# An attention and mixture-of-experts kernel: output projection one step later, gate product in a bank of its own, compression at the end of a step, expert choice in the next round

**Profiler page.** One profiled execution on the slowest core, in us unless ns is written; L12 is line 12 of the kernel. 1 busy time (PEld: TensorE's weight loads), 2 busy tenths in 40 slices (PEclk: granted clock), 3 DMA queues, 4 the chain that ended last, 5 costly groups with the idle time before them and its releaser, 6 DMA issues.

```text
span 1161.9 us, 23466 instructions
## 1 busy us (share of the span) xinstructions
PE 910.1 (78%) x6186; PEld 808.2 (70%) x6186; DVE 834.4 (72%) x2036; ACT 680.4 (59%) x1282; POOL 686.5 (59%) x936
## 2 busy tenths in 40 slices
PE   4888788688764399999999999999999999910000
PEld 4666676576653299999999999999999999910000
DVE  3367777677685688787878787878787877527775
ACT  0267767666776266666666666666666666514343
POOL 0145756655667436666666666666666666436554
PEclk9899998898898599999999999999999999965555
DMA  8358668758596389999999999999999999689999
GB/s 296 109 200 304 238 229 309 259 196 312 194 324 244 108 264 280 272 282 273 284 275 281 274 280 275 278 274 285 275 280 275 279 271 289 128 215 405 407 407 351
DMA packets 123960, 313.17 MB, mean 270 GB/s; under 512 B 21776, under 2 KB 22928, under 8 KB 114704
## 3 DMA queue, kind: packets, MB, share of 16 engines
q1 hardware_dynamic: 95248, 241.40, 59.7%
q0 software_dynamic: 28672, 71.32, 25.9%
HBM read 208.28 MB, written 104.40 MB: 269 GB/s over the span
## 4 chain that ended last, share of the span: by engine, by line
PE 63%; POOL 10%; DVE 10%; issue 5%; DMA 5%; ACT 3%; SPq 2%; POOLq 0%; DVEq 0%; ACTq 0%
PE bank L665 32%; PE bank L681 15%; PE bank L641 5%; PE bank L573 2%; POOL before_all L1263 2%; PE bank L602 2%; PE bank L527 2%; DMA out<-x_sb 2%; ACT x_sb L1176 2%; DMA w_gu<-running_sum_odd 2%; DVE oT L785 2%; POOL f_shift L1326 2%; POOL c_rstd L1217 1%; POOL f_rstd L1323 1%; DVE l_left L855 1%
## 5 line engine op out<-in xcount | busy, mean ns | idle before, releaser
L665 PE MATMUL bank<-xgT_lo,gu_hi 128*128 128x256 f32 x1024 | 296.4, 289 | 0.0
L665 PE MATMUL bank<-xgT_hi,gu_lo 128*128 128x256 f32 x1024 | 290.7, 284 | 0.0
L665 PE MATMUL bank<-xgT_hi,gu_hi 128*128 128x256 f32 x1024 | 290.6, 284 | 0.0
L665 PEld LDWEIGHTS bank<-xgT_lo,gu_hi 128*128 128x128 f32 x1024 | 197.0, 192 | 5.4
L665 PEld LDWEIGHTS bank<-xgT_hi,gu_lo 128*128 128x128 f32 x1024 | 197.5, 193 | 2.4
L665 PEld LDWEIGHTS bank<-xgT_hi,gu_hi 128*128 128x128 f32 x1024 | 197.1, 192 | 0.0
L1275 POOL DMA_INDIRECT xg<-token_table,rows_get x128 | 140.7, 1099 | 70.9 <-issue 42.7
L1107 ACT CAST xgT_hi<-bank 128x512 fp32r<-128x512 f32 x128 | 69.0, 589 | 187.8 <-PE bank L641 187.8
L926 DVE TENSOR_TENSOR gu_lo<-w_gu,gu_hi 128x2048 fp32r<-128x2048 f32 x64 | 146.8, 2293 | 37.2 <-ACT gu_hi L1113 30.7
L1285 POOL DMA_INDIRECT running_sum_odd<-x_sb,rows_put x64 | 122.5, 1915 | 41.6 <-issue 31.6
L1113 ACT CAST gu_hi<-w_gu 128x2048 fp32r<-128x2048 f32 x64 | 122.7, 1917 | 0.0
(11 more groups left out here) (163 smaller groups left out, 2142.9 us busy)
## 6 DMA issues: line engine op xcount, KB each, us to landing
w_gu<-w_experts SPq DMA_DIRECT2D x64, 1024.0 KB, 6.1
w_dn<-w_experts SPq DMA_DIRECT2D x64, 512.0 KB, 6.9
xT_sb<-xT SPq DMA_DIRECT2D x8, 2048.0 KB, 10.3
x_sb<-x SPq DMA_DIRECT2D x64, 256.0 KB, 3.7
running_sum_odd<-zero_rows SPq DMA_DIRECT2D x16, 1024.0 KB, 5.3
token_table<-x_sb SPq DMA_DIRECT2D x64, 256.0 KB, 2.1
running_sum<-x_sb SPq DMA_DIRECT2D x64, 256.0 KB, 2.6
x_sb<-running_sum SPq DMA_DIRECT2D x32, 512.0 KB, 7.8
```

What stands on the lines that cost most here:

```text
L665: last = nc.tensor.matmul(bank[2 + 4 * r + u][:, CAP * f:CAP * (f + 1)], w[:, r, at:at + P], t[:, r, k, :], start=(k == 0 and i == 0), sto ...
```

**Starting point.**

| | us |
|---|---|
| median of 3 runs | 1163.94 (1161.82 to 1164.68) |
| the profiled execution's own time | 1163.65 |
| its span in the profile | 1161.9 |
| TensorE matmul busy | 910.1 (78%) |
| VectorE busy | 834.4 (72%) |
| ScalarE busy | 680.4 (59%) |
| GpSimd busy | 686.5 (59%) |

**Task.**

```python
kv_latent = x @ W_to_kv.T
c = kv_latent @ W_compress.T                      # width 64
ch = layernorm(c) * ln_gamma + ln_beta
q, k, v = ch @ W_q_comp.T, *split(ch @ W_kv_comp.T)
q, k = rope(q), rope(k)
attn = softmax(where(causal, q @ k.T * scale, -1e30))
o = attn @ v
z = o @ W_comp2lat.T
x = layernorm(x + z @ W_to_kv + z @ W_out_res.T + b_out_res)
probs = softmax(x @ gate_w.T)                     # 64 experts
top_w, top_i = top_k(probs, 8)
onehot = one_hot(top_i.reshape(-1), 64)
pos = sum(cumsum(onehot, axis=0) * onehot) - 1    # place in the expert's list
valid = pos < 256
...
h = silu(xg @ w_gate) * (xg @ w_up)
y = h @ w_down
out = layernorm(x + scatter_add(y * top_w))
```

**Modification.** Five things are moved. The output projection and its gate product run three steps behind the scores (`LAG_OUT = 3`) while ScalarE's read of o and VectorE's oT stay at two (`LAG_O = 2`); the projection uses bank 6 alone and the gate product bank 7 alone. On TensorE the compression and the transposes of c stand at the end of a step, behind the product with v. ScalarE squares c in steps 1 and 3, reads `x_gate_in` in step 3 and the transposed c in step 5, and reads the gate product behind the exponential. VectorE norms c in step 4. The eight largest are found in step 5; `chosen_all` and the count are made in step 0 of the next round, and for the last pair in step 5.

```diff
@@ -49,7 +49,8 @@
 
 
 LAG_PROBS = 1
-LAG_OUT = 2
+LAG_O = 2
+LAG_OUT = 3
 LAG_RES = 3
 LAG_VAR = 4
 LAG_X1 = 5
@@ -530,14 +531,6 @@
                                          start=False, stop=True).then_inc(S("scores_done"), 1)
                     q1 = p + 1
                     if live(q1):
-                        if m == 4:
-                            wait(pe, "c_norm_done", 1, q1, 1)
-                            wait(pe, "x_gate_read", 2, q1, 2)
-                            for i in range(JT):
-                                last = nc.tensor.transpose(bank[0][:, P * i:P * (i + 1)],
-                                                           c_norm[:, 2 * i:2 * i + 2, :].rearrange("p t c -> p (t c)"),
-                                                           ident[:, :])
-                            last.then_inc(S("chT_ps"), 1)
                         if m == 5:
                             wait(pe, "chT_done", 1, q1, 1)
                             nc.tensor.matmul(bank[1][:, :], proj[:, 0, :], chT[:, :], start=True, stop=True
@@ -558,6 +551,42 @@
                                                         proj[:, 4, :], start=True, stop=True)
                             last.then_inc(S("v_ps"), 1)
 
+                    q, t = tile_at(p, m, LAG_OUT)
+                    if live(q):
+                        wait(pe, "oT_done", TILES, q, t + 1)
+                        wait(pe, "res_done", TILES, q, t)
+
+                        nc.tensor.matmul(bank[6][:, :], oT[:, t % 2, :], w_out_hi[:, :], start=True, stop=False)
+                        nc.tensor.matmul(bank[6][:, :], oT[:, t % 2, :], w_out_lo[:, :],
+                                         start=False, stop=True).then_inc(S("out_ps"), 1)
+
+                    if live(q):
+                        wait(pe, "logits_done", TILES, q, t)
+                        nc.tensor.matmul(bank[7][:, 0:E], oT[:, t % 2, :], w_out_gate_hi[:, :],
+                                         start=True, stop=False)
+                        nc.tensor.matmul(bank[7][:, 0:E], oT[:, t % 2, :], w_out_gate_lo[:, :],
+                                         start=False, stop=True).then_inc(S("logits_ps"), 1)
+                    q, t = tile_at(p, m, LAG_PROBS)
+                    if live(q):
+                        if t == 0:
+                            wait(pe, "v_done", 1, q, 1)
+                        wait(pe, "probsT_done", TILES, q, t + 1)
+                        wait(pe, "o_read", TILES, q, t)
+                        for i in range(t // 2 + 1):
+                            last = nc.tensor.matmul(bank[5][:, P * (t % 2):P * (t % 2 + 1)],
+                                                    v_sb[:, t % 2, i, :, :].rearrange("p w c -> p (w c)"),
+                                                    probsT[:, t % 2, P * i:P * (i + 1)],
+                                                    start=(i == 0), stop=(i == t // 2))
+                        last.then_inc(S("o_ps"), 1)
+                    if live(q1):
+                        if m == 4:
+                            wait(pe, "c_norm_done", 1, q1, 1)
+                            wait(pe, "x_gate_read", 2, q1, 2)
+                            for i in range(JT):
+                                last = nc.tensor.transpose(bank[0][:, P * i:P * (i + 1)],
+                                                           c_norm[:, 2 * i:2 * i + 2, :].rearrange("p t c -> p (t c)"),
+                                                           ident[:, :])
+                            last.then_inc(S("chT_ps"), 1)
                     qx, tiles = (p + 2, (0, 1)) if m == 7 else (q1, (2 * m + 2, 2 * m + 3))
                     if m == 0 and isinstance(p, int) and p == -1:
                         tiles = (0, 1, 2, 3)
@@ -575,35 +604,6 @@
                                                         start=(k == 0), stop=(k == KD - 1))
                             if s % JT == JT - 1:
                                 last.then_inc(S("compressed"), 1)
-                    q, t = tile_at(p, m, LAG_OUT)
-                    if live(q):
-                        wait(pe, "oT_done", TILES, q, t + 1)
-                        wait(pe, "res_done", TILES, q, t - 1)
-
-                        nc.tensor.matmul(bank[6 + t % 2][:, :], oT[:, t % 2, :], w_out_hi[:, :], start=True, stop=False)
-                        nc.tensor.matmul(bank[6 + t % 2][:, :], oT[:, t % 2, :], w_out_lo[:, :],
-                                         start=False, stop=True).then_inc(S("out_ps"), 1)
-
-                    q5, t5 = tile_at(p, m, LAG_RES)
-                    if live(q5):
-                        wait(pe, "logits_done", TILES, q5, t5 + 1)
-                    if live(q):
-                        nc.tensor.matmul(bank[5][:, 2 * P:2 * P + E], oT[:, t % 2, :], w_out_gate_hi[:, :],
-                                         start=True, stop=False)
-                        nc.tensor.matmul(bank[5][:, 2 * P:2 * P + E], oT[:, t % 2, :], w_out_gate_lo[:, :],
-                                         start=False, stop=True).then_inc(S("logits_ps"), 1)
-                    q, t = tile_at(p, m, LAG_PROBS)
-                    if live(q):
-                        if t == 0:
-                            wait(pe, "v_done", 1, q, 1)
-                        wait(pe, "probsT_done", TILES, q, t + 1)
-                        wait(pe, "o_read", TILES, q, t)
-                        for i in range(t // 2 + 1):
-                            last = nc.tensor.matmul(bank[5][:, P * (t % 2):P * (t % 2 + 1)],
-                                                    v_sb[:, t % 2, i, :, :].rearrange("p w c -> p (w c)"),
-                                                    probsT[:, t % 2, P * i:P * (i + 1)],
-                                                    start=(i == 0), stop=(i == t // 2))
-                        last.then_inc(S("o_ps"), 1)
 
             rounds(pe, body)
 
@@ -767,6 +767,18 @@
             nc.vector.tensor_copy(ramp_h[:, :], ramp_f[:, :, :].rearrange("p h n -> p (h n)")
                                   ).then_inc(S("const_done"), 1)
 
+            def choose(q):
+                if isinstance(q, int) and q == 0:
+                    dve.wait_ge(S("dummy_stored"), 16 * 3 * (DUMMY // P))
+                wait_apart(dve, ("top8_done", 1, q, 1))
+                for s in range(TILES):
+                    last = nc.vector.match_replace(l_left[:, s, :], top8[:, s, :], l_cen[:, s, :], TAKEN)
+                last.then_inc(S("l_left_done"), 1)
+                wait(dve, "l_left_done", 1, q, 1)
+                nc.vector.tensor_scalar(chosen_all[:, :, bass.ds(q * TILES, TILES)],
+                                        l_left[:, :, :].rearrange("p t e -> p e t"), 0.5 * TAKEN, None,
+                                        ALU.is_lt).then_inc(S("chosen_done"), 1)
+
             def body(p):
                 for m in range(TILES):
                     if live(p):
@@ -778,7 +790,7 @@
                     if live(q):
                         wait(dve, "exp_done", TILES, q, t + 1)
                         nc.vector.reciprocal(exp_inv[:, t:t + 1], exp_sum[:, t:t + 1]).then_inc(S("inv_done"), 1)
-                    q, t = tile_at(p, m, LAG_OUT)
+                    q, t = tile_at(p, m, LAG_O)
                     if live(q):
                         wait(dve, "o_read", TILES, q, t + 1)
                         low = oT[DC:P, t % 2, :]
@@ -791,7 +803,7 @@
                         wait(dve, "x1_done", TILES, q, t - 3)
                         wait(dve, "inv_done", TILES, q, t + 1)
                         wait(dve, "mean_done", TILES, q, t - 7)
-                        nc.vector.scalar_tensor_tensor(y_sb[:, t % 4, :], bank[6 + t % 2][:, :], exp_inv[:, t:t + 1],
+                        nc.vector.scalar_tensor_tensor(y_sb[:, t % 4, :], bank[6][:, :], exp_inv[:, t:t + 1],
                                                        x_sb[:, t, :], ALU.mult, ALU.add,
                                                        accum_out=y_sum[:, t:t + 1]).then_inc(S("res_done"), 1)
                     q1 = p + 1
@@ -820,7 +832,7 @@
                         wait(dve, "x_loaded%d" % m, 16, p, 16)
                         nc.vector.tensor_tensor(x_sb[:, m, :], x_sb[:, m, :], bias_sb[:, :], ALU.add
                                                 ).then_inc(S("xb_done"), 1)
-                    if m == 3 and live(q1):
+                    if m == 4 and live(q1):
                         wait(dve, "c_rstd_done", 1, q1, 1)
                         wait(dve, "x_gate_read", 2, q1, 2)
                         wait(dve, "chT_ps", 1, q1, 0)
@@ -838,26 +850,20 @@
                             wait(dve, "l_cen_done", 1, q3, 1)
                             nc.vector.tensor_scalar_max(l_cen[:, :, :], l_cen[:, :, :], LOG_TINY
                                                     ).then_inc(S("l_ready"), 1)
+                            wait_apart(dve, ("l_ready", 1, q3, 1))
+                            for s in range(TILES):
```

(84 more changed lines are left out.)

**Predicted.** No attention engine was taken as full; a good part of the round was latency between engines. Eight rounds at 3.5 to 4 us give 28 to 32 us, the drain 1 to 2: 1163.9 - 30 = 1134 us, range 1116 to 1154.

**After the run.** New time over old: 0.9904, so faster.

The changed kernel takes 1151.63 us (median of 4 runs, 1151.41 to 1153.41) against 1163.13 us before on the same chip: ratio 0.9904, 95% interval 0.9887 to 0.9921, or 11.5 us less. Forecast were 30 us less. The profiled span fell from 1161.9 to 1151.6 us, and the gain lies in the attention stage: from the last product with v of one pair to that of the next, seven rounds took 39.4, 40.5, 41.7, 43.0, 41.5, 41.3 and 31.2 us before, 36.8, 40.4, 40.7, 40.8, 40.8, 38.4 and 29.8 after, 10.7 us less in all. The drain, from the last such product to TensorE's first list matmul, took 22.6 us before and 23.6 after.

A forecast was written before the change was run, and what follows sets the result against it.

The forecast's parts named there:

- 3.5 to 4 us a round off: Attention stage: net time saved in each round after something comes back on VectorE; 28 to 32 us over eight rounds.
- v_sb and c_norm: TensorE in the attention round: the waits for these two stay, about 3 us between them.
- the extra step: Attention stage: oT gets a whole step more before the output projection reads it, towards removing 5.0 us of waits a round.
- Nearly all of the 5.0 us a round should go: TensorE before the output projection: its waits for VectorE's oT, 2.67 + 0.94 + 1.42 us a round, almost vanish.
- its other side: VectorE's residual stalls behind q and k projections, steps 5 to 7: 6 us a round lost against 5 gained, 1171 us; slower 0.09.
- The second source of the longest wait for oT (2.67 us): GpSimd's count, l_raw and x_gate end in ScalarE's x_gate_in copy ahead of oT; now one step later, within the 5.0 us.
- The choice ahead of the softmax sum: At the drain: expert choice comes before the softmax sum and its wait, taken to save 1 to 2 us.

**Why the prediction was half wrong.**

The direction was right and the size was not: 30 us were forecast, 11.5 measured, within the range of 1116 to 1154 us. "Four rounds" are here those of pairs 1 to 4, from the product with v in step 0 of one pair to that four pairs on.

**The step that failed is "3.5 to 4 us a round off".** Seven rounds became 10.7 us shorter in all, 1.5 us a round, and the four rounds 1.0 us a round (166.6 to 162.7 us). The sum took the removed wait for oT as time won. TensorE's idle time in four rounds only fell from 28.7 to 27.6 us: the waits for oT and v_sb (18.8 and 6.2 us) went, waits for probsT (20.2 us) and for qT (2.0) came, and those for c_norm grew from 3.7 to 4.9. TensorE's busy time fell by 2.8 us, and its clock still dropped in every one of the four rounds. Of the smaller terms, v_sb and c_norm were taken to stay at about 3 us a round, where the rows read say 2.24 + 1.54 = 3.8. That the total came out faster is partly luck: the reason named first, the extra step, costs time by itself.

**The main cause of the gain is the later work on c, not the later projection.** In the kernel before, with only that moved (squares in steps 1 and 3, x_gate_in in step 3, c_norm in step 4, the transposes of c at the end of step 4, their read in step 5), the kernel takes 1139.57 us, 23.3 us less. Of the other parts, the extra step alone (1177.20 us) and the late compression alone (1178.15 us) each make the kernel before slower, and the choice put back in the changed kernel makes no difference. The change without the later work on c was not run. The rest of the change gives 12 us of it back: with the late compression and choice added it takes 1147.13 us, and with the third step of lag too it is the changed kernel, 1151.63 us. Two chains show why. First the kernel before (chain of waits, start, duration, what), then the one with only the work on c moved:

```profile
226.91 0.80 PE bank L583
227.70 0.43 PE bank L584
...
228.40 1.01 PE bank L602 x4
229.41 0.64 PE bank L517 x3
230.05 1.28 PE bank L527 x2
231.33 0.11 PE bank L529
231.44 1.81 PE bank L543 x2
```

```profile
216.06 0.65 PE bank L605 x4
216.71 0.33 PE bank L518 x3
217.04 0.65 PE bank L528 x2
217.69 0.06 PE bank L530
217.74 0.96 PE bank L536 x2
```

Before, TensorE waited for c_norm in the middle of step 4 and had the output projection, the product with v, the next transposes and scores still ahead of the q projection: 231.44 - 225.32 (start of the transposes of c) = 6.1 us. With the transposes at the end of the step it did the first two ahead of the wait: 217.74 - 216.06 = 1.7 us, and in the changed kernel 227.44 - 224.52 = 2.9 us. The scores took 1.28 us before and 0.65 with only the work on c moved, which is the clock.

**TensorE's clock is the term that the sum did not have.** In the same four rounds, with the same matmuls, TensorE was busy 137.90 us before at a mean granted clock of 0.91, and 123.65 us at 1.00 with only the work on c moved; the rounds took 166.6 and 148.8 us. So 14.3 of 17.8 us are TensorE's own work going at its upper level of 2.4 GHz, and 3.6 us are idle time. In one round of the kernel before TensorE stood still 2.67, 2.24 and 0.94 us within 9 us (218.1 to 226.9), the clock fell during the third stall, and the mean over the stretch from the transposes of c on was 0.60:

```profile
225.30:231.40 6.10, 5.14 (x19) 3.94 (x20) 3.48 (x7) 3.95 (x10) 3.96 (x9) 0.60 0.96 341
```

The changed kernel stands still 1.83, 1.98 and 1.35 us at the same place, and its clock falls to 0.50 (1.2 GHz) too, during the third, so it keeps the loss (busy 135.14 us in four rounds, clock 0.91):

```profile
226.00:230.00 4.00, 4.00 (x8) 1.77 (x7) 1.02 (x4) 2.00 (x6) 1.73 (x3) 0.50 0.96 371
```

The size of it shows within one program: in the changed kernel with only choice and count put back, a round without a fall took 37.9 us (TensorE busy 31.06) and one with two falls 40.7 (busy 34.01). Stalls of 1.76 and 1.35 us left the clock up in the first, stalls of 1.85 and 1.35 us at the same place stood ahead of a fall in the second, so the falls stand beside the stalls, but which stalls bring one is not shown. The Trainium skill, "TensorE: Matmul & The Clock Gate", section "HAM oscillation — how this bites in real kernels", describes idle gaps that put the array back to the low clock anew in every iteration of a loop; in the kernel before it was so with waits for other engines: the means of the four rounds were 0.92, 0.88, 0.92 and 0.92.

**"Nearly all of the 5.0 us a round should go" failed.** The prediction gave the projection's extra step this credit. The waits for oT did go (18.8 us in four rounds before), but 20.2 us of waits for probsT came. A good part of both is the same lateness of ScalarE, which copies o and then probsT in one order behind the norm and x_gate_in, and these hang on GpSimd's count, l_raw and x_gate. With the count's eight additions spread over steps 1 to 7 the changed kernel took 1140.92 us, 10.7 us less, and the waits for probsT fell to 13.1 us; where the rest of them comes from was not run apart. A wait moves to the next reader when its source stays. The Trainium skill, "PSUM — Partial Sum Buffer", section "Engine vs sequencer instructions", calls ScalarE's queue strict FIFO; the trace agrees, as the copy of oT starts at 221.45 us right behind x_gate_in, though the product that it reads had ended at 218.61 (217.90 + 0.71).

**The extra step costs instead of paying.** By itself in the kernel before (with its banks and the later read of the gate product) it made 1177.20 us, 14.4 more. The prediction had the reason, VectorE's residual waiting for the projection of its own step, as its other side and priced it at 6 us a round in steps 5 to 7. It waits 30.8 us in four rounds there. In the changed kernel it is 10.5 us, 2.6 a round, and putting the projection ahead of q, k and v gave 1141.18 us, 10.5 less. So what the late compression did for the change was to clear that path: with the compression put back ahead of the projection the changed kernel took 1165.76 us, and VectorE waited 33.3 us. It is no gain in itself: alone in the kernel before it made 1178.15 us, since the compression then no longer covered the work on oT and TensorE waited 30.3 us for it.

**The second source of the longest wait for oT (2.67 us) was right, and undervalued.** The prediction saw that x_gate_in, behind the count, l_raw and x_gate, stood ahead of oT and would come a step later, but took it as part of the same 5.0 us. It belongs to the part that gives 23.3 us. With only that part moved ScalarE no longer waits for x_gate (3.4 us in four rounds before), the longest wait for oT falls from 2.7 to 1.4 us and the longest for c_norm from 2.2 to 0.7. How much of the gain is x_gate_in and how much the place of the transposes was not run apart.

**The drain did not gain.** The choice ahead of the softmax sum was to give 1 to 2 us; the drain took 23.6 us instead of 22.6, and with choice and count put back as they were the changed kernel took 1152.90 us, no difference that can be told from 1151.63.

**What to carry to other kernels.**

Before a wait is taken off a sum, follow what it waits for back to its source: if that stays, another reader can wait as long (18.8 us for oT became 20.2 for probsT). Where engines run in a loop of steps, a consumer moved into its producer's step waits for all that the producer does first. And look at the clock beside the waits: in the kernel before, TensorE stood still 7.2 us a round and lost another 3.6 us a round through slower work behind its longest stalls, while waits of up to 1.0 us, 22.4 us of them in four rounds, left the clock at 0.99. Short waits can be cheaper than fewer long ones of the same sum.

**What the runs showed of the hardware that was not expected.**

- The changed kernel with the projection put back to two steps had 22.4 us of waits for oT in four rounds, none over 1.0 us, at a clock of 0.99; the changed kernel had 20.2 us for probsT, up to 2.0 us, at 0.91, and TensorE was busy 8.9 us longer with the same work.
- VectorE's oT (64x128, two operands in SBUF) takes 0.29 us as a rule, but 1.21 us once in each of four rounds of the changed kernel, where it starts beside GpSimd's x_gate (128x512); it ends 0.15 us after that does:

```profile
217.48 1.21 DVE L797 TENSOR_TENSOR oT<-o_full,oT 64x128 fp32r<-64x128 f32 x1 [1.46 <-ACT o_full L1052]
```

```profile
217.27 1.27 POOL L1222 TENSOR_TENSOR x_gate<-x_gate_in,bias_gate 128x512 f32<-128x512 f32 x1
```

The Trainium skill, "SBUF — State Buffer", section "Summary: rules for kernel authors", says that of a VectorE operation with two SBUF inputs and a GpSimd operation that reads SBUF the one issued second is blocked in full until the first has finished; these rows agree. Another row of the same round does not: oT at 222.03 us took 0.29 us in the midst of GpSimd's c_rstd (128x8, 220.88 to 222.52), and there the measurement decides.
